# A second sort of 232 edge columns by target and source tile, with their rows fetched by one-hot products

### What is the reference?

```python
# L3: N = 3125, H = 128, 100000 edges, 16 edge types
et = edge_emb_W[edge_type]
m_in = jnp.concatenate([x[src], et], axis=-1)
m = jax.nn.relu(m_in @ msg_W.T + msg_b)
agg = jax.ops.segment_sum(m, dst, num_segments=x.shape[0])
deg = jax.ops.segment_sum(jnp.ones_like(dst, dtype=x.dtype), dst, num_segments=x.shape[0])
agg = agg / jnp.clip(deg, 1.0)[:, None]
out = agg @ upd_W.T + upd_b
h = x + out
# then a layer norm of h, times ln_g, plus ln_b; x = x + that
```

### What does the change do?

The first 576 of the 808 columns are gathered as before. The other 232 are sorted a second time, by pairs of target tile and source tile, into 864 columns of which each has one target tile and one source tile. TensorE counts and ranks the edges within the first two of the three matrix passes of L1, VectorE turns that into places, and GpSimd writes the records by 232 indirect DMAs, four to a group, each group behind the one two before it. In the message stage a fetch from HBM is then replaced for these columns by a product of a one-hot of the sources (`src_hot`) with the source tile, which lies in SBUF. The stage becomes 144 rounds of 4 gathered and 6 fetched columns; the tile numbers of a round are read into 16 registers of TensorE. One-hots are held for 3 rounds, gathered rows for 6. The core of the diff:

```diff
+ROUNDS = 144
+GA, GB2, GH = 4, 6, 3
+NA, NB = GA * ROUNDS, GB2 * ROUNDS
+MC = NCH - NA
+RW2 = NB + MC
+PAIR = GA + GB2
+RING = 3
+GATHERED = 6
...
+            for g in range(MC // 4):
+                if g >= 2:
+                    pool.wait_ge(S(f"records_sorted{g % 2}"), 8 * EC + 16 * 4 * (g // 2))
+                    pool.nop(nofuse=True)
+                for c in range(4 * g, 4 * g + 4):
+                    nc.gpsimd.indirect_dma_start(
+                        out=part_d, out_offset=bass.IndirectOffsetOnAxis(ap=place2_i[:, c:c + 1], axis=0),
+                        in_=rec[:, NA + c, :], in_offset=None, bounds_check=TP * RW2 - 1).then_inc(S(f"records_sorted{g % 2}"), 16)
...
-            def gather(s):
-                for a in range(GM):
+            pool.nop(nofuse=True)
+            for i in range(ROUNDS):
+                if i >= GATHERED:
+                    pool.wait_ge(S("scattered"), i - GATHERED + 2)
+                    pool.nop(nofuse=True)
+                for a in range(GA):
                     nc.gpsimd.indirect_dma_start(
-                        out=msg[:, s, a, :], out_offset=None, in_=table_d,
-                        in_offset=bass.IndirectOffsetOnAxis(ap=gs[:, s, a:a + 1], axis=0)).then_inc(S(f"gathered{s}"), 16)
-            for s in range(GS):
-                pool.wait_ge(S("gather_index"), s + 1)
-                gather(s)
-            with pool.Fori(1, TURNS // 2) as i:
-                for s in range(GS):
-                    pool.wait_ge(S("gather_index"), i * GS + (s + 1))
-                    pool.wait_ge(S("messages_summed"), i * GS + (s + 1 - GS))
-                    pool.nop(nofuse=True)
-                    gather(s)
-            for s in range(4):
-                pool.wait_ge(S("gather_index"), TURNS // 2 * GS + (s + 1))
-                pool.wait_ge(S("messages_summed"), TURNS // 2 * GS + (s + 1 - GS))
-                gather(s)
+                        out=msg[i % GATHERED][:, a, :], out_offset=None, in_=table_d,
+                        in_offset=bass.IndirectOffsetOnAxis(ap=rec[:, i * GA + a, 0:1], axis=0)).then_inc(S(f"gathered{i % GATHERED}"), 16)
...
+            def count_columns():
+                pe.wait_ge(S("spare_inputs_made"), 1)
+                for i in range(NT):
+                    last = mm(SM[0:COPIES, 0:MC], marker(i), marks[i], i == 0, i == NT - 1)
+                last.then_inc(S("spare_results_made"), 1)
+                before_group("spare_results_read", 1, 0, 24)
...
+            def rank_round(t, b):
+                i = 4 * RANK_TILES.index(t) + b // 2
+                if b % 2 or b // 2 > 3 or i >= NT:
+                    return
+                pe.wait_ge(S("spare_inputs_made"), 3)
+                pe.wait_ge(S("spare_results_read"), i + 2)
+                mm(SM[:, 0:MC], upto_b[:, :], marks[i], True, False)
+                mm(SM[:, 0:MC], picked[:, i, 0:1].to_broadcast([COPIES, TP]), base_parts, False, True).then_inc(S("spare_results_made"), 1)
...
-            def add_types(slot, half):
-                for q in range(4):
-                    last = mm(SM[:, q * TP:(q + 1) * TP], type_hot[slot % 3][:, half * 4 + q, :], type_stack[:, :])
-                last.then_inc(S("type_terms"), 1)
-            pe.wait_ge(S("type_steps"), MARKS + 1)
-            add_types(0, 0)
-            def sum_block(i, block):
-                pe.wait_ge(S("lanes_made"), i * 1 + 1)
-                _, at = nc.values_load_multi_w_load_instructions(
-                    tile_at[0:1, group(i, 4 * GM)], engines=[mybir.EngineType.PE], min_val=0, max_val=(NT - 1) * TP,
-                    skip_runtime_bounds_check_because="a count of at most 24 bucket starts, times 128")
-                for half in range(2):
-                    if not (isinstance(i, int) and i == TURNS - 1 and half):
-                        pe.wait_ge(S("types_added"), i * 2 + (half + 1))
-                        if half:
-                            pe.wait_ge(S("type_steps"), i * 1 + (MARKS + 2))
-                        add_types(block + half, 1 - half)
-                    pe.wait_ge(S("messages_made"), i * 2 + (half + 1))
-                    for s in (2 * half, 2 * half + 1):
-                        for a in range(GM):
-                            last = nc.tensor.matmul(flat[:, bass.ds(at[s * GM + a], TP)], msg[:, block % 2 * 4 + s, a, :],
-                                                    hot[:, block % 3, s * GM + a, :], start=False, stop=False, skip_group_check=True)
-                        last.then_inc(S("messages_summed"), 1)
...
+            def type_term(out_ap, u, c, stop):
+                return nc.tensor.matmul(out_ap, type_hot[u][:, c, :], type_stack[:, :], start=True, stop=stop, skip_group_check=True)
+            def scatter(messages, u, first, at):
+                for c, to in enumerate(at):
+                    last = nc.tensor.matmul(flat[:, bass.ds(to, TP)], messages[:, c, :], hot[u][:, first + c, :],
+                                            start=False, stop=False, skip_group_check=True)
+                return last
+            def offsets(i, half):
+                first = i * OFFSETS + half * 8
+                return nc.values_load_multi_w_load_instructions(
+                    offset_at[0:1, first:first + 8] if isinstance(i, int) else offset_at[0:1, bass.ds(first, 8)],
+                    engines=[mybir.EngineType.PE], min_val=0, max_val=(NT - 1) * TP,
+                    skip_runtime_bounds_check_because="a tile number of at most 24, times 128")[1]
+            def fill(u, half, at):
+                for c in range(GH):
+                    out_ap = SM[:, c * TP:(c + 1) * TP]
+                    type_term(out_ap, u, GA + half * GH + c, False)
+                    last = nc.tensor.matmul(out_ap, src_hot[u][:, half * GH + c, :], NMf[:, bass.ds(at[c], D)],
+                                            start=False, stop=True, skip_group_check=True)
+                last.then_inc(S("blocks_filled"), 1)
+            def message_round(i, u, g, first):
+                before, g_before = (u + RING - 1) % RING, (g + GATHERED - 1) % GATHERED
+                at = offsets(i, 0)
+                pe.wait_ge(S("hots_made"), i + 1)
+                if not first:
+                    pe.wait_ge(S("blocks_bent"), i * 3)
+                for c in range(GA):
+                    last = type_term(SM[:, c * TP:(c + 1) * TP], u, c, True)
+                last.then_inc(S("blocks_filled"), 1)
+                if not first:
+                    scatter(bent_ring[2 * before + 1], before, GA + GH, at[0:3])
+                pe.wait_ge(S("blocks_bent"), i * 3 + 1)
+                fill(u, 0, at[3:6])
+                more = offsets(i, 1)
+                if not first:
+                    pe.wait_ge(S("messages_made"), i * 1)
+                    scatter(msg[g_before], before, 0, (at[6], at[7], more[0], more[1]))
+                pe.wait_ge(S("blocks_bent"), i * 3 + 2)
+                fill(u, 1, more[2:5])
+                scatter(bent_ring[2 * u], u, GA, more[5:8]).then_inc(S("scattered"), 1)
+            for u in range(GATHERED):
+                message_round(u, u % RING, u, u == 0)
+            with pe.Fori(1, ROUNDS // GATHERED) as i:
+                for u in range(GATHERED):
+                    message_round(i * GATHERED + u, u % RING, u, False)
...
+            def copy_type_sums(i):
+                act.wait_ge(S("blocks_filled"), 3 * i + 1)
+                A_(type_sums[i % RING], SM[:, 0:GA * TP], ACT.Copy).then_inc(S("blocks_bent"), 1)
+            def bend_block(i, half):
+                act.wait_ge(S("blocks_filled"), 3 * i + half + 2)
+                A_(bent_ring[(2 * i + half) % (2 * RING)].rearrange("p b n -> p (b n)"), SM[:, 0:GH * TP], ACT.Relu).then_inc(S("blocks_bent"), 1)
+            def bend_gathered(i):
+                act.wait_ge(S("types_added"), i + 1)
+                A_(msg[i % GATHERED], msg[i % GATHERED], ACT.Relu).then_inc(S("messages_made"), 1)
+            for i in range(ROUNDS):
+                copy_type_sums(i)
+                if i:
+                    bend_gathered(i - 1)
+                bend_block(i, 0)
+                bend_block(i, 1)
+            bend_gathered(ROUNDS - 1)
...
+            def place_pairs():
+                for i in range(NT):
+                    dve.wait_ge(S("spare_results_made"), i + 3)
+                    v.scalar_tensor_tensor(ranked, code, float(i + 1), SM[:, 0:MC], ALU.is_equal, ALU.mult).then_inc(S("spare_results_read"), 1)
+                    dve.wait_ge(S("spare_results_read"), i + 3)
+                    o(v.tensor_tensor(place2, place2, ranked, ALU.add))
+                o(v.tensor_copy(place2_i, place2))
+                o(v.tensor_scalar(spare_i, place2_i, 7, None, ALU.logical_shift_right))
+                o(v.tensor_scalar(place2_i, place2_i, TP - 1, None, ALU.bitwise_and))
+                o(v.scalar_tensor_tensor(place2_i, place2_i, float(RW2), spare_i, ALU.mult, ALU.add))
```

(178 more changed lines are left out.)

208 lines of the change are left out of this document (139 added, 69 removed).

### Where does the old version spend its time?

One profiled execution on the slowest core, in us unless ns is written; L12 is line 12 of the kernel. 1 busy time (PEld: TensorE's weight loads), 2 busy tenths in 40 slices (PEclk: granted clock), 3 DMA queues, 4 the chain that ended last, 5 costly groups with the idle time before them and its releaser, 6 DMA issues.

```text
span 5787.7 us, 63329 instructions
## 1 busy us (share of the span) xinstructions
PE 3158.3 (55%) x18816; PEld 1833.2 (32%) x18817; DVE 3702.9 (64%) x4849; ACT 1811.1 (31%) x2589; POOL 3820.8 (66%) x2520
## 2 busy tenths in 40 slices
PE   1322222222216667774336777799999954444445
PEld 1322222222202222223332222344444544433443
DVE  5799888988849989996998999211211042222223
ACT  1000000000014469995446999300111031111112
POOL 0488888888888889988888999600000057777775
PEclk6555555555557789996558999899999965555555
DMA  9522222222249933435993343677566622222222
GB/s 410 171 1 1 1 1 1 1 1 1 1 102 355 342 103 103 109 92 190 314 316 109 103 109 94 201 279 277 197 232 227 239 62 68 68 68 68 68 69 57
DMA packets 468233, 753.53 MB, mean 130 GB/s; under 512 B 285071, under 2 KB 366014, under 8 KB 430506
## 3 DMA queue, kind: packets, MB, share of 16 engines
q1 hardware_dynamic: 298152, 694.94, 35.1%
q0 software_dynamic: 163840, 54.71, 9.3%
q10 hardware_dynamic: 6146, 2.68, 0.2%
HBM read 569.33 MB, written 163.52 MB: 127 GB/s over the span
## 4 chain that ended last, share of the span: by engine, by line
POOL 21%; PE 21%; issue 20%; DVE 18%; DMA 11%; ACT 3%; SPq 1%; POOLq 1%; DVEq 1%; ACTq 0%
PE PS L692 17%; POOL edge_weight_and_count L635 16%; DVE tiles L1616 7%; POOL tiles L666 6%; DVE feature_major L1556 5%; DMA tiles<-edge_weight_and_count 4%; DVE tiles L1609 4%; DMA tiles<-message_table,gather_index 4%; DMA copies_then_records<-edge_count 3%; PE PS L1024 2%; PE PS L816 1%; ACT copies_then_records L1159 1%; DVE tiles L1799 1%; ACT tiles L1320 1%; DVE smax L1568 0%
## 5 line engine op out<-in xcount | busy, mean ns | idle before, releaser
L656 POOL DMA_INDIRECT sorted_edges<-record_slot,place_slot x784 | 1630.9, 2080 | 274.9 <-issue 228.5
L666 POOL DMA_INDIRECT tiles<-message_table,gather_index x808 | 822.9, 1018 | 1195.4 <-DMA message_table<-feature_major 949.4
L635 POOL DMA_INDIRECT edge_weight_and_count<-weight_and_count,target x784 | 1234.1, 1574 | 441.9 <-issue 241.6
L692 PE MATMUL PS<-tiles 128*64 128x392 f32 (+2 forms) x4008 | 752.6, 473 | 820.6 <-DVE tiles L1792 358.8
L692 PE MATMUL PS<-tiles,node_major 128*128 128x448 f32 (+1 forms) x2100 | 810.4, 546 | 11.7 <-ACT node_major L1085 10.4
L736 PE MATMUL PS<-consts,key_slot 128*128 128x128 f32 x798 | 195.6, 422 | 1022.0 <-DVE target L1431 1018.4
L1616 DVE SCALAR_TENSOR_TENSOR tiles<-tiles,copies_then_records 128x1568 f32<-128x1568 f32 (+1 forms) x400 | 698.2, 1780 | 13.0 <-ACT tiles L1190 12.6
L1556 DVE SCALAR_TENSOR_TENSOR feature_major<-tiles,s,feature_major 128x1600 f32<-128x1600 f32 (+3 forms) x384 | 679.2, 1846 | 36.4 <-ACT tiles L1146 36.2
L692 PEld LDWEIGHTS PS<-tiles 128*64 128x64 f32 (+2 forms) x4008 | 268.3, 136 | 1180.7 <-DVE tiles L1616 400.2
L1799 DVE TENSOR_TENSOR tiles<-PS,tiles 128x512 f32<-128x512 f32 x202 | 139.7, 692 | 778.6 <-DMA tiles<-message_table,gather_index 774.6
L692 PEld LDWEIGHTS PS<-tiles,node_major 128*128 128x128 f32 (+1 forms) x2100 | 400.2, 193 | 399.6 <-issue 382.1
(11 more groups left out here) (270 smaller groups left out, 3624.8 us busy)
## 6 DMA issues: line engine op xcount, KB each, us to landing
tiles<-edge_weight_turned SPq DMA_DIRECT2D x72, 1568.0 KB, 7.5
tiles<-edge_count SPq DMA_DIRECT2D x72, 1568.0 KB, 7.1
tiles<-edge_weight_and_count SPq DMA_DIRECT2D x48, 1600.0 KB
edge_weight_and_count<-feature_major SPq DMA_DIRECT2D x48, 1568.0 KB, 39.5
copies_then_records<-edge_count SPq DMA_DIRECT2D x192, 392.0 KB
tiles<-edge_weight_and_count SPq DMA_DIRECT2D x48, 1536.0 KB, 9.0
edge_weight_turned<-copies_then_records SPq DMA_DIRECT2D x48, 768.0 KB, 4.8
tiles<-sorted_types SPq DMA_DIRECT2D x101, 192.0 KB, 2.9
```

What stands on the lines that cost most here:

```text
L635: nc.gpsimd.indirect_dma_start(out=edge_d, out_offset=bass.IndirectOffsetOnAxis(ap=idx[:, s, a:a + 1], axis=0), in_=pay[:, s, a, :], in_of ...
L656: nc.gpsimd.indirect_dma_start(out=rec_d, out_offset=bass.IndirectOffsetOnAxis(ap=place_slot[:, s, a:a + 1], axis=0), in_=rec_slot[:, s, a ...
L666: nc.gpsimd.indirect_dma_start(out=msg[:, s, a, :], out_offset=None, in_=table_d, in_offset=bass.IndirectOffsetOnAxis(ap=gs[:, s, a:a + 1] ...
L692: return nc.tensor.matmul(out_ap, lhsT, rhs, start=start, stop=stop)
```

### How long did it take before?

| item | value |
|---|---|
| busy: TensorE, VectorE, ScalarE, GpSimd | 3158.3, 3702.9, 1811.1, 3820.8 us |
| mean granted TensorE clock | 0.708 |
| gathers of the message stage (L666) | 808, busy 822.9 us, idle before them 1195.4 us, of it 949.4 us ahead of the first |
| last 55 transfers of the sort (L656), after 3,650 us | busy 58.8 us, idle 18.3 us |
| scatter matmuls (L1024) | 1616 instructions for 808 columns |

### What happened to the run time?

The kernel now needs 0.86% more time.

The kernel got slower: 5844.68 us (5837.65 to 5849.87, 8 runs) against 5793.67 us before (5790.97 to 5797.88, 8 runs), a ratio of 1.0086 with a 95% interval of 1.0075 to 1.0097. The profiled execution's span is 5840.8 us, 53.1 us longer than before.

What follows compares the result with a forecast made beforehand. The prediction took a chain of one-hots, add, ReLU and products to bound the message stage at 7.1 us a round, 1,025 us; 5792 - 44 + 10 gave about 5758 us, between 5640 and 5885.

Steps and rivals of the forecast that it cites:

- GpSimd sets the pace before, the chain sets it after: Message stage: gathers paced it at 1.32 us a column, 1,069 us; afterwards one-hots, add, ReLU and products follow one another.
- A round is 7.0 us at full clock: Message stage: one-hots 1.5, 0.6 and 0.45 us, add 0.69, ReLU 0.63, gaps 0.3, products 2.6, types 0.2.
- With a clock of 0.94 a round is about 7.1 us: Message stage: attention's clock at 67% busy, applied to 68% busy; 144 rounds take 1,025 us, 44 us less than before.
- the forecast's own chain: Message-stage round from TensorE's end of the round before: one-hots, type add, ReLU, then ten TensorE products; 7.0 us at full clock.
- If the clock averages 0.7, the kernel takes 5885 us: Message stage, strongest way to the other side: 8.0 us a round, 1,150 us in all; slower had chance 0.33.
- 10 us for counting, ranking and set-up: L1 passes and set-up: counting and ranking, last places ahead of a VectorE scaling, longer set-up; 10 us added.
- The new transfers run while GpSimd was idle: Before the message stage: the 232 new transfers use idle GpSimd time and end before L2's last pass needs them.
- If the chain overlaps better, 5600 us: Message stage, faster case: the chain overlaps more than seen and the gathers set the round; no chance of its own.
- 6 us a round: Message stage: the gathers' time per round if the chain overlaps better, giving a kernel of 5600 us.

### Why was the prediction wrong?

The prediction said 5758 us, faster by 0.6%; measured were 5844.68 us, slower by 0.86%. The time lies in its range, and the direction is wrong. Of the miss of 87 us, 67 are in the message stage, which got 23.4 us longer where 44 us less were forecast, and 20 are outside it, where 30 us were added instead of 10 (34 in L1, 4 less elsewhere).

**The main cause.** The change replaces 808 gathered columns by 144 rounds of ten columns (4 gathered, 6 fetched by products), because 232 sorted columns become 864 padded ones. A round therefore has to stay below 7.49 us (the 1,078.6 us from first gather to last scatter before, divided by 144) to win anything, and below 7.26 us to win back what L1 lost as well. It takes 7.65 us. Two things make it so. First, VectorE adds the types to the gathered rows behind the one-hots of a later round, and those wait for TensorE's end of the round before: at full clock 3.4 us of one-hots and add, 0.65 us of ReLU and 2.9 us of products follow one another, 7.00 us. With the add called ahead of the one-hots, and nothing else changed, a round took 5.96 us and the kernel 5607.34 us, 3.4% faster than before the change. Second, this chain leaves TensorE idle for 1.95 us in every round, and its granted clock falls for part of the time: 0.89 on average, rounds of 7.0, 8.1 and 8.6 us. In two long rounds all of the loss was in the products behind the wait, which took 3.99 and 4.49 us instead of 2.86. With a product of zeros put into that wait the clock was 1.00, every round about 7.0 us, and the kernel took 5760.66 us, 0.84% faster than before the change. On top of both, the second sort's counting made the L1 layers 34 us longer.

**"GpSimd sets the pace before, the chain sets it after": right.** Before, VectorE's adds waited for gathers for 753.3 of 1,060 us. After, 284 of 417 us of the gathers' idle time ended with TensorE. The chain was put together from the right links: the two calls of the add and the one-hots, exchanged, took the round to 5.96 us.

**"A round is 7.0 us at full clock": right.** The trace has 7.00 us. The agreement to the last digit is in part luck: in the chain the one-hots took 2.7 us where 2.55 were forecast (the source one-hots, put at 0.45 us, took 0.69), and 0.16 us instead of 0.3 lay between the engines. Without the source one-hots, in the one execution of that kernel, a round was 6.34 us.

**"With a clock of 0.94 a round is about 7.1 us": the step that failed.** The clock was read from attention, where TensorE was busy 67% of the time and had 0.94, and carried over by a forecast busy share of 68%. In the message stage TensorE was busy 76% of the time, 72% in a round at full clock, and had 0.89. The mean round was 7.65 us, so 144 rounds with their start and end took 1,102 us instead of 1,025: 77 us, the largest error of the sum (10 us of it came back, since the stage before took 1,078.6 us and not 1,069). Two things were wrong in the step. The level of the clock was too high, which is the smaller part: the forecast's own chain, 4.2 us of the other engines and 2.8 us of TensorE, gives about 7.3 us at 0.89 (an estimate), some 30 us in all. The price of a fallen clock was too low: the forecast spread it evenly over TensorE's time, but 85% of the half-clock time fell on the products behind the wait, which the chain holds, and 15% on the part of the round where TensorE has time to spare. The gap was in the prediction's own chain: TensorE has nothing to do from the end of its first fetch until the ReLU of the gathered rows is done. The Trainium skill, "TensorE: Matmul & The Clock Gate", section "What's actually happening", says that the gate sets the rate by how busy the engine has been recently. The runs agree with that: 76% busy with a wait of 1.95 us in a full-clock round had 0.89; 80% with a wait of 1.28 us, the source one-hots left out, had 1.00; and 85% with the wait cut to 1.08 us by the product of zeros had 1.00. That the recent past counts, and not the stage's average, shows with the add ahead of the one-hots: busy 89% of the time, TensorE had 0.95, and each of the 22 falls of its clock in the stage came during a wait of 1.6 to 3.9 us or at most 1.6 us behind one.

**"If the clock averages 0.7, the kernel takes 5885 us": right in kind, too low in price.** The clock was named as the strongest way to the other side, and it was. The forecast's own chain gives 8.2 us a round at 0.7, not 8.0, which alone is some 25 us more. It took far less than 0.7, since 0.89 together with L1 was enough, and a chance of 0.33 for slower was too low for a forecast gain of 34 us against a clock for which the only row of this stage, that of the kernel before, had 0.50.

**"10 us for counting, ranking and set-up": wrong by 24 us.** L1 got 34 us longer. 18.6 us of it are one wait: TensorE comes to the count at the last tile of the first pass, at 3,810 us, and VectorE begins the tile rows for it only then, behind the scaling of H and the centring of weights, after 116 us of idleness. With that work moved ahead of the scaling, L1 took 459.0 us instead of 483.2 (449.3 before the change), and the kernel 5822.16 us, 0.34% slower than before the change instead of 0.86%. The prediction counted instructions, and did not ask in which order VectorE comes to them.

**"The new transfers run while GpSimd was idle": right.** The 232 transfers, busy 237.9 us, ran between 3,987 and 4,312 us. L2 took 504.7 us from its first node tile to the next layer norm, against 505.6 us before.

**"If the chain overlaps better, 5600 us": right as a price.** It did not overlap in this change. With the add called ahead of the one-hots it did: the kernel took 5607.34 us at 5.96 us a round, and GpSimd's gathers filled the time, 5.9 us for four, as in the forecast's "6 us a round".

### What carries over to other kernels?

In a loop over several engines, write down for each call which semaphore it waits for and what stands behind it in the same queue: an operation that is ready, here the add of the types, must not stand behind one that waits for the end of the round. Where TensorE waits in every round, take a forecast at full clock and one with a partly fallen clock, and do not carry a clock over from a stage with the same busy share; ask also whether the slow stretch falls on work that the chain waits for; and when a padded scheme replaces a dense one, divide the old stage's time by the new number of rounds first, which gives the round that must be beaten.

### What did the runs show of the hardware?

A product that computes nothing made the kernel faster: 1.0 us of TensorE work more in each of 144 rounds, and 1.7% less time than the change without it had (ratios to the kernel before of 0.9916 and 1.0086). The clock reacted to small differences: with a wait of 1.28 us in a round of 6.34 us it never fell, with one of 1.95 us in a round of 7.00 us it fell again and again, 67 of 138 rounds being longer than 7.5 us. With the add ahead of the one-hots it was 0.95 in spite of 89% busy, with rounds between 3.7 and 10.2 us: there TensorE waits seldom but long (25 waits in 500 us, the longest 3.9 us), and the clock fell at such waits. At the end of them stand gathers, for which VectorE's add waited 159.5 us of the 500.

In the changed kernel the instruction of a gather took 0.96 us on GpSimd, but 1.6 us (median of 139) where it began under VectorE's target one-hots.
